# Windowed attention with convolution: a new order of copies and spreads, the second linear map on two row tiles, one bank of scores

### What is the reference?

```python
v = groupnorm(x)                                      # 32 groups of 2 channels
qkv = jnp.einsum('bhwc,oc->bhwo', v, w_qkv)
win = qkv[:, ri[:, None, :, None], ri[None, :, None, :], :]
...
attn = jnp.einsum('bhwid,bhwjd->bhwij', q, k) * HEAD_DIM ** (-0.5) + bias
attn = jax.nn.softmax(attn, axis=-1)
out = jnp.einsum('bhwij,bhwjd->bhwid', attn, v)
...
canvas = canvas.at[:, ri[:, None, :, None], ri[None, :, None, :], :].add(tmp)
h1 = jnp.einsum('bhwc,oc->bhwo', canvas, w1) + b1
h1 = (h1 - mu) * jax.lax.rsqrt(var + 1e-05) * ln_g + ln_b
h1 = jax.nn.gelu(h1, approximate=False)
return x + jnp.einsum('bhwc,oc->bhwo', h1, w2) + b2
```

### What was edited?

Four orders and one product change:

- ScalarE copies q of the first half (and the attention result before it) ahead of the first half's exponential; it was behind it.
- VectorE does the statistics directly after the first shift, then a spread of values, then the variance. The addition of y moves ahead of the hidden layer's scaling, and the other spread goes to the end of the step. The first inversion comes after the first normalisation.
- GpSimd takes the pixel deviations ahead of the first weighing, and its bias addition no longer waits for the second scores. SyncE issues the load of the residual first and that of x last of its group.
- The second linear map used weights of 128 rows by 256 columns with zeros in them. It now takes rows 0 to 63 and rows 64 to 127 separately, each against 128 columns, into two banks. The images of the hidden layer are laid out in another order for it. The scores of both halves share one bank, which frees the second bank.

```diff
@@ -110,11 +110,11 @@
         ones32 = sb("ones32", HCOLS, bf16)
         lng = sb("lng", 1)
         lnb = sb("lnb", 1)
-        w2_s = sb("w2_s", 4 * C)
+        w2_s = sb("w2_s", 2 * C)
         b2_row = sb("b2_row", C)
 
         ps = ctx.enter_context(nc.psum_tensor("ps", [P, 8 * BANK], fp32))
-        XT, QK, VY, SC, TB, OB, HB = 0, BANK, 2 * BANK, (3 * BANK, 4 * BANK), 5 * BANK, 6 * BANK, 7 * BANK
+        XT, QK, VY, SC, TB, OB, HB = 0, BANK, 2 * BANK, 4 * BANK, 5 * BANK, 6 * BANK, 7 * BANK
         GN_AT, VAR_AT = XT + HCOLS, HB + HCOLS
 
         weights_in = sem("weights_in")
@@ -288,12 +288,12 @@
             def iteration(i, par):
                 if runs(i, par, LAG_SCORE):
                     get_v(i, par)
+                if runs(i, par, LAG_HID):
+                    load_res(i, par, LAG_HID)
+                if runs(i, par, LAG_PROJ):
+                    put_v(i, par, 0)
                 if runs(i, par, -1):
                     load_x(i, par, -1)
-                if runs(i, par, LAG_PROJ):
-                    put_v(i, par, 0)
-                if runs(i, par, LAG_HID):
-                    load_res(i, par, LAG_HID)
                 if runs(i, par, LAG_AV + 1):
                     get_o(i, par, LAG_AV + 1)
                 if runs(i, par, LAG_PROJ):
@@ -350,8 +350,6 @@
             def add_b2(i, par):
                 q = (par - LAG_HID) % 2
 
-                if runs(i, par, LAG_SCORE):
-                    pool.wait_ge(scored[1], steps(i, par, LAG_SCORE))
                 pool.wait_ge(xres_in[q], landed(i, par, LAG_HID, 2))
                 xr = view(xres[q], 0, PX, 0, (C, IMGS), (1, C))
                 nc.gpsimd.tensor_tensor(xr, xr, view(b2_row, 0, PX, 0, (0, IMGS), (1, C)), ALU.add).then_inc(biased, 1)
@@ -359,10 +357,10 @@
             def iteration(i, par):
                 if runs(i, par, 0):
                     group_rstd(i, par, 0)
+                if runs(i, par, LAG_HID):
+                    pixel_rstd(i, par)
                 if runs(i, par, LAG_SCORE):
                     weigh(i, par, 0)
-                if runs(i, par, LAG_HID):
-                    pixel_rstd(i, par)
                 if runs(i, par, LAG_HID):
                     add_b2(i, par)
                 if runs(i, par, 0):
@@ -459,14 +457,14 @@
                     copy_v(i, par, 0)
                 if runs(i, par, LAG_HID):
                     copy_hid(i, par)
-                if runs(i, par, LAG_SCORE):
-                    exponential(i, par, 0)
                 if runs(i, par, LAG_AV):
                     copy_av(i, par, LAG_AV, 0)
                 if runs(i, par, LAG_PROJ):
                     copy_q(i, par, 0)
                 if runs(i, par, LAG_AV):
                     copy_w(i, par, 1)
+                if runs(i, par, LAG_SCORE):
+                    exponential(i, par, 0)
                 if runs(i, par, LAG_PROJ):
                     copy_k(i, par, 0)
                 if runs(i, par, LAG_AV):
@@ -561,13 +559,13 @@
             def shift(i, par, j):
                 windows = ((UNIT, 32), (2, 2), (5, 3), (1, 3))
                 dve.wait_ge(scored[j], steps(i, par, LAG_SCORE))
-                nc.vector.tensor_reduce(view(top[j], 0, P, 0, (2, 32), (1, 2)), view(ps, 0, P, SC[j], *windows), AX.XY,
+                nc.vector.tensor_reduce(view(top[j], 0, P, 0, (2, 32), (1, 2)), view(ps, 0, P, SC, *windows), AX.XY,
                                         ALU.max).then_inc(maxed[j], 1)
                 dve.wait_ge(maxed[j], steps(i, par, LAG_SCORE))
                 after(dve, weighted[j], steps(i, par, LAG_SCORE, 1))
                 for w in range(2):
                     ins = nc.vector.tensor_tensor(view(prob[j], 0, P, w * NT, (18, 32), (3, 3), (1, 3)),
-                                                  view(ps, 0, P, SC[j] + 2 * w, (UNIT, 32), (5, 3), (1, 3)),
+                                                  view(ps, 0, P, SC + 2 * w, (UNIT, 32), (5, 3), (1, 3)),
                                                   view(top[j], 0, P, w, (2, 32), (0, 3), (0, 3)), ALU.subtract)
                 ins.then_inc(shifted[j], 1)
 
@@ -604,42 +602,41 @@
                 q = (par - LAG_OUT) % 2
                 dve.wait_ge(y_done[u], steps(i, par, LAG_OUT))
                 dve.wait_ge(biased, steps(i, par, LAG_OUT))
-                xr = view(xres[q], 0, PX, u * C, (2 * C, 2), (4 * C, 4), (1, C))
-                nc.vector.tensor_tensor(xr, view(ps, 0, PX, VY, (4 * C, 2), (C, 4), (1, C)), xr,
+                xr = view(xres[q], 0, PX, u * 2 * C, (C, 2), (4 * C, 4), (1, C))
+                nc.vector.tensor_tensor(xr, view(ps, 0, PX, VY, (BANK, 2), (C, 4), (1, C)), xr,
                                         ALU.add).then_inc(y_added[u], 1)
 
             def iteration(i, par):
-                if runs(i, par, LAG_AV):
-                    widen_v(i, par, LAG_AV, 1)
                 if runs(i, par, LAG_SCORE):
                     shift(i, par, 0)
                 if runs(i, par, 0):
                     group_stats(i, par, 0)
+                if runs(i, par, LAG_AV):
+                    widen_v(i, par, LAG_AV, 1)
+                if runs(i, par, 0):
                     group_var(i, par, 0)
-                if runs(i, par, LAG_SCORE):
-                    invert(i, par, 0)
-                if runs(i, par, 0):
-                    normalise(i, par, 0)
                 if runs(i, par, LAG_OUT):
                     add_y(i, par, 0)
                 if runs(i, par, LAG_HID):
                     pixel_var(i, par)
+                if runs(i, par, 0):
+                    normalise(i, par, 0)
                 if runs(i, par, LAG_SCORE):
+                    invert(i, par, 0)
                     shift(i, par, 1)
                 if runs(i, par, 0):
                     group_stats(i, par, 1)
-                if runs(i, par, LAG_SCORE):
-                    widen_v(i, par, LAG_SCORE, 0)
-                if runs(i, par, 0):
                     group_var(i, par, 1)
                 if runs(i, par, LAG_SCORE):
                     invert(i, par, 1)
                 if runs(i, par, 0):
                     normalise(i, par, 1)
+                if runs(i, par, LAG_OUT):
+                    add_y(i, par, 1)
                 if runs(i, par, LAG_HID):
                     scale_hid(i, par)
-                if runs(i, par, LAG_OUT):
-                    add_y(i, par, 1)
+                if runs(i, par, LAG_SCORE):
+                    widen_v(i, par, LAG_SCORE, 0)
 
             whole(dve, iteration)
 
@@ -689,15 +686,15 @@
 
             def scores(i, par, j):
                 q = (par - LAG_SCORE) % 2
-                after(pe, shifted[j], steps(i, par, LAG_SCORE, 1))
-                nc.tensor.matmul(ps[:, SC[j]:SC[j] + SCOLS], one_hot[0:96, :],
+                after(pe, shifted[1 - j], steps(i, par, LAG_SCORE, 1 - j))
+                nc.tensor.matmul(ps[:, SC:SC + SCOLS], one_hot[0:96, :],
                                  view(bias_parts, 0, 96, 0, (0, 32), (1, UNIT)), start=True, stop=False)
                 pe.wait_ge(k_in[j][q], landed(i, par, LAG_SCORE, HEADS))
                 for k in range(PAIRS):
                     for g in range(2):
                         for a in range(4):
                             at = (k * 8 + g * 4 + a) * 30
-                            to = SC[j] + (k * 2 + g) * 60
+                            to = SC + (k * 2 + g) * 60
                             ins = nc.tensor.matmul(ps[32 * a:32 * a + 32, to:to + 60], qbd[j][:, at:at + 32],
                                                    view(kmask[j], 0, P, k * GP + g * 45 + a * 10, (QCOLS, 4), (1, UNIT)),
                                                    start=False, stop=(k, g) == (PAIRS - 1, 1))
@@ -738,7 +735,7 @@
                         ki, kj = divmod(n, 3)
                         ins = nc.tensor.matmul(
                             view(ps, 64 * s, 64, HB + ki * 9 + kj, (PX, 4), (18, 4), (2, 4)), w1_bd[:, :],
-                            view(canvas, 0, P, n * NWIN + s * 32, (64, 2), (1, 32)), start=False, stop=n == NT - 1)
+                            canvas[:, n * NWIN + s * 64:n * NWIN + (s + 1) * 64], start=False, stop=n == NT - 1)
                 ins.then_inc(hid_done, 1)
 
             def variance(i, par):
@@ -761,9 +758,12 @@
                 if not runs(i, par, LAG_PROJ):
                     after(pe, y_added[1 - u], steps(i, par, LAG_OUT, 1 - u))
                 for m in range(2):
-                    at = (2 * u + m) * PX
-                    ins = nc.tensor.matmul(ps[0:PX, VY + m * 4 * C:VY + (m + 1) * 4 * C], act_hid[:, at:at + PX], w2_s[:, :],
-                                           start=True, stop=True)
+                    at = (2 * m + u) * PX
+
+                    for e in range(2):
+                        ins = nc.tensor.matmul(view(ps, 0, PX, VY + e * BANK + m * C, (2 * C, 2), (1, C)),
+                                               act_hid[64 * e:64 * e + 64, at:at + PX], w2_s[64 * e:64 * e + 64, :],
```

(11 more changed lines are left out.)

### What did one profiled run look like?

The page is one execution under the profiler, slowest core; times in us unless marked ns, Lnnn a source line. Parts: engine busy times, 40 slices in busy tenths (PEclk is TensorE's granted clock), DMA queues, the critical chain, the costliest instruction groups (busy, mean ns, idle before and its releaser), DMA issues.

```text
span 10395.9 us, 476982 instructions
## 1 busy us (share of the span) xinstructions
PE 9644.4 (93%) x186368; PEld 7742.2 (74%) x186368; DVE 8578.1 (83%) x28705; ACT 7590.2 (73%) x14330; POOL 4840.3 (47%) x4115
## 2 busy tenths in 40 slices
PE   8999999999999999999999999999999999999998
PEld 6777777777777777777777777777777777777776
DVE  7888888888888888888888888888888888888887
ACT  6777777777777777777777777777777777777776
POOL 4444444444444444444444444444444444444444
PEclk9999999999999999999999999999999999999999
DMA  5666666666666666666666666666666666666666
GB/s 143 169 169 169 169 169 170 168 166 169 169 169 168 170 169 168 168 169 170 170 170 169 169 170 168 168 169 167 169 169 169 170 168 168 168 169 168 169 168 157
DMA packets 4215498, 1744.98 MB, mean 168 GB/s; under 512 B 3403680, under 2 KB 4149792, under 8 KB 4215456
## 3 DMA queue, kind: packets, MB, share of 16 engines
q1 hardware_dynamic: 3003040, 1442.28, 55.1%
q10 hardware_dynamic: 1212416, 302.12, 13.4%
HBM read 894.12 MB, written 660.60 MB: 150 GB/s over the span
## 4 chain that ended last, share of the span: by engine, by line
DVE 41%; PE 34%; ACT 12%; issue 12%; DVEq 0%; ACTq 0%; DMA 0%; SPq 0%; POOL 0%; POOLq 0%
DVE vd L593 14%; PE ps L726 8%; PE ps L739 6%; ACT qbd L384 6%; PE ps L686 5%; PE ps L701 5%; PE ps L676 4%; DVE prob L569 4%; DVE xn L556 4%; DVE top L564 4%; ACT L404 3%; DVE total L576 3%; PE ps L714 3%; DVE xres L608 3%; DVE gn_st L529 3%
## 5 line engine op out<-in xcount | busy, mean ns | idle before, releaser
L331 POOL TENSOR_TENSOR gn_rstd<-gn_var,minus_half 128x4 f32<-128x4 f32 x1024 | 1034.3, 1010 | 4167.5 <-DVE gn_var L548 4167.5
L726 PEld LDWEIGHTS ps<-turned,vd 128*64 128x64 f32 x65536 | 2080.7, 138 | 596.6 <-ACT turned L410 519.3
L593 DVE TENSOR_SCALAR vd<-vc,cst 128x512 f32<-128x512 f32 x4096 | 2367.7, 638 | 0.1
L726 PE MATMUL ps<-turned,vd 128*64 128x36 f32 x65536 | 2287.9, 227 | 3.7 <-ACT turned L410 3.7
L410 ACT ACTIVATE turned<-ps 64x288 f32<-64x288 f32 x4096 | 1729.5, 422 | 181.8 <-PE ps L714 135.1
L564 DVE TENSOR_REDUCE top<-ps 128x64 f32<-128x576 f32 x1024 | 770.3, 752 | 1154.0 <-PE ps L701 1153.9
L339 POOL TENSOR_TENSOR wgt<-prob,total 128x288 f32<-128x288 f32 x2048 | 1427.6, 719 | 423.9 <-DVE total L579 423.9
L357 POOL TENSOR_TENSOR xres<-xres,b_row 81x1024 f32<-81x1024 f32 x512 | 1208.8, 2361 | 817.6 <-DMA xres<-in_x 817.6
L686 PE MATMUL ps<-wv_s,xn 128*90 128x128 f32 x8192 | 1097.5, 277 | 221.7 <-DVE xres L608 221.4
L714 PE MATMUL ps<-cst,wgt 128*128 128x128 f32 x8192 | 1299.2, 280 | 0.0
L393 ACT ACTIVATE vnat<-ps 90x512 f32<-90x512 f32 x1024 | 606.8, 593 | 930.6 <-PE ps L686 915.9
(11 more groups left out here) (68 smaller groups left out, 14211.5 us busy)
## 6 DMA issues: line engine op xcount, KB each, us to landing
o_scr<-att ACTq DMA_DIRECT2D x2048, 144.0 KB, 3.7
canvas<-o_scr SPq DMA_DIRECT2D x512, 576.0 KB, 5.7
vc<-v_scr SPq DMA_DIRECT2D x4096, 60.0 KB, 2.2
v_scr<-vnat SPq DMA_DIRECT2D x1024, 180.0 KB, 3.4
kmask<-knat SPq DMA_DIRECT2D x4096, 45.0 KB, 4.3
xin<-in_x SPq DMA_DIRECT2D x512, 320.0 KB, 3.3
xres<-in_x SPq DMA_DIRECT2D x512, 320.0 KB
out_y<-xres SPq DMA_DIRECT2D x512, 320.0 KB, 3.1
```

The source lines that it names most:

```text
L593: ins = nc.vector.tensor_scalar(view(vd[j], 0, P, h * HD, (8 * C, 4), (C, 8), (1, HD)), view(vc[q], 0, P, j * 8 * HD, (IMGS * HD, 4), (HD, ...
L726: ins = nc.tensor.matmul(ps[64 * e:64 * e + 64, to:to + 36], vd[r // 2][:, at:at + C], view(turned[r], 0, P, ((k * 4 + a) * 2 + e) * 18, ( ...
```

### How fast was the old version?

| | before |
|---|---|
| median of 3 runs | 10392.21 us (10383.31 to 10407.08) |
| profiled execution, its own time | 10397.7 us |
| span of the profiled execution | 10395.9 us |
| granted TensorE clock, mean | 0.997 |
| TensorE (PE) busy | 9644.4 us, 93% |
| VectorE (DVE) busy | 8578.1 us, 83% |
| ScalarE (ACT) busy | 7590.2 us, 73% |
| GpSimd (POOL) busy | 4840.3 us, 47% |
| DMA engines, mean busy share of one | about 0.6 in every slice |

### What did the forecast say?

It took TensorE as the bound, its idle time mostly two waits. 10392 - 406 (q copy) - 200 (addition) - 350 (second map), with some 60 us of new waits given back, made about 9500 us, between 9250 and 9880.

### Did it help?

The kernel now needs 8.6% less time.

| | before | after |
|---|---|---|
| median | 10395.8 us (10383.3 to 10407.1) | 9500.3 us (9498.1 to 9512.3) |
| ratio to before, 95% interval | | 0.914 [0.913, 0.916] |
| span of the profiled execution | 10395.9 us | 9499.4 us |
| granted TensorE clock, mean | 0.997 | 0.998 |
| TensorE busy / idle | 9644.4 / 751.5 us | 9298.8 / 200.6 us |

The kernel became 895 us faster. First the page of the changed kernel: busy time and share of each engine, then the chain that ended last, by engine and by line.

What follows compares the result with a forecast made beforehand.

Steps and rivals of the forecast that it cites:

- The bound: TensorE, busy 18.8 of 20.3 us a step, bounds the kernel; its 751 us of idle time can be had.
- two waits: TensorE's k projection waits 406 us for the q copy, its v projection 222 us for VectorE's last addition.
- the 60 us of new waits: In the step's second half ScalarE's copies run just ahead of TensorE; some 60 us of gain become new waits.
- The early copy of q: On ScalarE, copying q ahead of the exponential should take away TensorE's 406 us wait before k.
- The earlier addition of y: On VectorE, putting the addition ahead of the scaling and spreading gives it slack: some 200 us less.
- The second map on two row tiles: On TensorE, about 1.07 us a call should become 0.6 to 0.8: 250 to 450 us less, 350 in the sum.
- One bank of scores costs nothing: The two score groups lie half a step apart and each is read at once, so sharing a bank costs nothing.
- The strongest way to the other side: VectorE's serial chain becomes the bound, maxima come late, TensorE waits longer: about 10550 us; chance of slower 0.05.

### Why was the prediction right?

It said 9500 us and the kernel takes 9500.3. The sum was right and its terms were not: two errors of about 200 us cancelled. That the number came out to the microsecond is luck.

**The bound.** TensorE's own idle time, 751 us, was read as the thing to be had, 628 us of it in two waits. That holds: both are gone after the change, and idle time is 201 us. Read off the two pages alone, even the terms would look right: idle time fell by 551 us (forecast 546, with the 60 us of new waits taken off) and busy time by 346 (forecast 350 for the map). But with all the new orders and the old map idle time was already down to 118 us, and busy time had fallen by 179 with the same work for TensorE, so neither figure belongs to one term.

**The early copy of q, 406 us.** With all other orders in place, moving the copy gave 421 us (10008 to 9587 us), as said. What was wrong is that it was taken as a term of its own. Moved alone in the kernel before, it cost 565 us: the exponential came late, VectorE stood 2.95 us at the inversion, and everything behind it in VectorE's queue was late for TensorE. It pays only together with the new orders of the other engines.

**The earlier addition of y, 200 us.** Mis-sized: the new orders of VectorE, GpSimd and SyncE alone gave 390 us. The prediction saw that one spread of values takes 3.33 us beside GpSimd's bias addition and called it room for VectorE (over a microsecond a step; VectorE's busy time fell by 0.94), instead of time on the path. It was on the path: the spread is the costliest line of the chain that ended last, 14% of the span, and with only that spread moved, the kernel before took 10115 us, 290 less. The waits for y and for q shrank together from 628 to 49 us, at the price of a new one of 375. In one step of the kernel before, the four instructions of that spread read (duration in ns, least, median, longest):

```profile
L593 DVE TENSOR_SCALAR vd<-vc,cst x4: 473/475/2145, 5005.1 to 5008.0; 128x512 f32<-128x512 f32 x4
```

A spread of 0.475 us took 2.145 us while GpSimd's addition of 2.35 us ran. The Trainium skill, "SBUF — State Buffer", section "SBUF: two separate sides", says that VectorE, for certain of its instructions, and GpSimd share a port pair by an exclusive lock, and that the other "fully blocks"; the 2.145 us are what that looks like here.

**The second map on two row tiles, 350 us less 60 of new waits.** Mis-sized: on top of all orders the map brought 86 us (9587 to 9500 us). TensorE's own turn at it shortened about as forecast, by 315 us in all from the map's first matmul to the next group's. Some 230 us came back, in two places that the prediction did not look at; it looked at ScalarE. The first is TensorE itself: in the traces of the two kernels the groups right before and right behind the map take 148 us longer in all, and the weights behind the map wait 0.16 us each time where they waited for nothing before. No run shows why. The second is SyncE's queue, which issues all transfers but the attention results in one fixed order: TensorE's turn ahead of the scores grew by 84 us, because the k of the first scores, whose copy ends at 5015.83, is issued at 5018.23, behind the loads of x and of the canvas, and lands when TensorE already waits. With k issued ahead of x the kernel took 9356 us, 144 less; some of that wait (62 of 141 us) came with the new orders and not with the map.

**One bank of scores costs nothing.** Nothing contradicts it: no wait of TensorE for the shift shows after the change. The bank was not changed by itself in any run.

**The strongest way to the other side** was VectorE as the bound. It did not come: with the spread put back beside GpSimd in the changed kernel, VectorE was 90% busy and the time rose by 32 us only. The real way to the other side was not seen. With q copied late, the shorter map lengthens the wait for q from 0.79 to about 0.95 us a step, and behind most of these waits the granted clock falls to half for several microseconds. With the map alone the kernel took 10758 us at a mean clock of 0.931, 360 more than before; with the map computed twice once a step, and so more work, the wait was 0.50 us, the clock 0.998 and the time 10369 us. With q copied late in the whole change it took 10595 us at 0.924, where the old map with the same orders took 10008 at 0.997. The length of the wait is not the whole of it: with the q copy moved alone TensorE waited 0.78 us or more 1015 times at another place, and the clock did not fall there.

**The main cause** of the 895 us is the new orders: all of them with the old map took 9587 us, about 810 less. Those of VectorE, GpSimd and SyncE give 390 us by themselves; moving one spread out of the way in the kernel before gave 290. In the changed kernel the same spread put back costs 32 us, so there the other moves cover for it. The q copied before the exponential gives 421 us on top, and only on top. The map is a small part (86 us), and by the clock it would cost some 580 us without the early q copy.

### What carries over to other kernels?

In a pipeline of fixed queues the waits in one engine's rows do not add up as terms: move one instruction group alone, and see in which queue the lateness comes out. An instruction that takes four times its median beside another engine's work is to be looked for on the path, not counted as spare room; the chain that ended last, by line, names it. Before a matmul is shortened, look at the wait that follows it: here it grew by 0.17 us a step, and the granted clock fell behind it. Look too at the matmuls next to it, which may take longer. After TensorE's waits are gone, look at the order in which the transfers are issued.
